# A transformer block on one core: the w2 blocks' loads and stores and the next chunk's head work put in another order

## The chip, the cores and the metric

One core of a Trainium2 chip runs the whole program. The time is the device time of one execution in microseconds (us); the median of three executions is what is compared. TensorE is called PE here, VectorE DVE, ScalarE ACT, GpSimd POOL; SP is the engine whose queue issues nearly all DMAs.

## The reference

A conditioned transformer block over x of shape (2, 2048, 576), 16 heads of 36, hidden width 2304:

```python
mod = swish(c) @ w_mod + b_mod                     # shift, scale, gate, twice
xn  = ln(x) * (1 + sc_msa) + sh_msa
q, k, v = heads(xn @ w_qkv + b_qkv);  q = ln(q, g_q);  k = ln(k, g_k)
o   = softmax(q k^T * HD**-0.5) v
x   = x + g_msa * (o @ w_proj + b_proj)
xn2 = ln(x) * (1 + sc_mlp) + sh_mlp
x   = x + g_mlp * (gelu(xn2 @ w1 + b1) @ w2 + b2)
```

## The kernel before, in words

Matrix products in full precision are built from f16 halves: a value is cut into a high half and the rest, and three products are added.

**Attention** goes in eight groups (batch row x four heads), each in 16 units (head x chunk of 512 queries), each unit in eight steps of 256 keys. In a step PE makes the scores, ACT the exponential (L770), PE the sums over v. The loop of each engine is written out by hand, so every engine has a fixed order, and semaphores tie them together. At step 6 ACT copies the sums of the unit before out of PSUM (`keep_sums`, L734), and SP's `store_sums` writes them to DRAM with four DMAs.

**The last group** (group 7) has no next group's q and k to prepare; in its place it prepares the second half of the program. In units 1 to 9 DVE turns w2 into seven mixed blocks of halves for a fast matrix product: `vector_blocks` takes the nine pairs of w2 rows one by one; at step 0 three mixes (L1621 to L1623), at step 2 two high halves (L1628, L1629), at steps 4 and 6 the two low halves (L1632, L1634). SP's `sync_blocks` loads the rows of a pair (`w2_in`, two buffers) and stores the halves (`w2_parts`, two buffers). Each of its parts counts in `w2_step`, four per pair. In the same units the sums of the first chunk are made into the projection's input: for each of five slices k, SP's `load_sums` brings the sums and the inverse denominators, DVE adds and multiplies (`add_o` L1814, `multiply_o` L1818), ACT cuts the high half (`high_o` L1740, after step 7 of units 1, 3, 4, 5, 7), DVE the low half (`low_o` L1823). In units 9 to 12 PE projects the four tiles of chunk 0 (L2032), each from the second on after DVE's `gate_part` of the one before. SP's `sync_early` issues the loads for all that: in unit 0 the first head sums and the projection weights, in unit 1 x, the gates and b1, in unit 8 the first four ring blocks.

**The second half** goes over eight chunks of 512 tokens. A ring of four slots holds weight blocks, 12 per chunk, which `load_block` fetches in order as slots come free. For chunk J PE runs `up` (the hidden stage, L2080 and L2073: 18 tiles of 128 hidden features, four PSUM banks), then `project(J + 1)` (L2051), then `down(J)` (L2123). In the hidden stage ACT makes the gelu of each tile (L1769), DVE's `hidden` mixes and halves each pair of tiles (six instructions, L1927 to L1935) and ACT's `high` cuts their high halves. The same head work for chunk J + 1 lies in the stage too: `add_o`, `multiply_o`, `high_o`, `low_o`, for k = 0 and 1 ahead of the first gelu, for k = 2 to 4 between the nine pairs (adds after pairs 1, 2 and 4, the last `low_o` after pair 5; pairs are counted from 0). `project(J + 1)` waits for all five `low_o`. Two slots (k % 2) hold the head data, so `load_sums` of k waits for the `low_o` of k - 2.

```python
pe.wait_ge(self.olo_ready, KC * (J + 1))    # project: all five low_o of its chunk
if k >= 2:
    sp.wait_ge(self.olo_ready, J * KC + k - 1)   # load_sums: its slot is free
```

Of the kernel before, what the change touches and what calls it, by code (L numbers as in the profile page):

```python
# [6 lines left out]
F32 = mybir.dt.float32  # L7
# [352 lines left out]
def attention_mlp(nc, keep, place, x, c, w_mod, b_mod, w_qkv, b_qkv, g_q, g_k, b2, sums_dram, den_dram, rden_dram, mods_dram, out, halves,  # L360
# [3 lines left out]
    with ExitStack() as ctx:  # L364
# [122 lines left out]
        def _(sp):  # L487
# [61 lines left out]
            def unit(G, u):  # L549
# [36 lines left out]
                if G == GROUPS - 1:  # L586
                    rest.sync_blocks(sp, u)
# [8 lines left out]
                if G == GROUPS - 1:  # L596
                    if u == 0:
                        sp.wait_ge(w_stored, 32 * SLICES + 32)
                    rest.sync_early(sp, u)
                if r is not None:  # L600
# [823 lines left out]
class Mlp:  # L1424
# [19 lines left out]
    ADD_AT, LOW_AT = {1: 2, 2: 3, 4: 4}, {0: 1, 2: 2, 3: 3, 5: 4}  # L1444
    TURN_WITH = {2: (0, 1), 3: (2, 3), 4: (4,)}

    def __init__(self, nc, ctx, keep, place, ps, ends, x, sums_dram, den_dram, rden_dram, out, halves, b1, w2, gates_dram):
# [26 lines left out]
        self.w2_in = sb("w2_in", [P, 2, 4, HALF], F32, 75520)  # L1474
        self.w2_mix = sb("w2_mix", [P, 5, HALF], F32, 176384)
        self.w2_parts = sb("w2_parts", [P, 2, 2, 7, HALF], F16, 182144)
# [115 lines left out]
    def sync_blocks(self, sp, u):  # L1592
        if u < PAIRS:
            if u == 0:
                sp.wait_ge(self.ends.scores_ready, (self.UNITS_DONE - UNITS) * STEPS)
            else:
                sp.wait_ge(self.w2_step, 4 * u - 3)
# [3 lines left out]
        j = u - 2  # L1601
        if 0 <= j < PAIRS:
            sp.wait_ge(self.w2_step, min(4 * j + 6, 4 * PAIRS))
            for half in range(2):
                sp.dma_start(self.halves.w2[:, :, j, half, :].rearrange("m p n -> p m n"), self.w2_parts[:, j % 2, half, :, :]).then_inc(self.w2_stored, 16)

    def vector_blocks(self, dve, u, s):
# [5 lines left out]
        w, mix = self.w2_in[:, j % 2, :, :], self.w2_mix  # L1613
        hi, lo = self.w2_parts[:, j % 2, 0, :, :], self.w2_parts[:, j % 2, 1, :, :]
        if s == 0:
# [3 lines left out]
            else:  # L1619
                dve.wait_ge(self.w2_step, 4 * j)  # L1620
# [3 lines left out]
        if s == 2:  # L1624
            if j >= 2:
                dve.wait_ge(self.w2_stored, 32 * j - 32)
# [6 lines left out]
        if s == 6:  # L1633
# [36 lines left out]
    def sync(self, sp):  # L1670
# [11 lines left out]
        for J in range(self.CHUNKS):  # L1682
# [3 lines left out]
            if more:  # L1686
                self.load_sums(sp, J + 1, (2, 3))
                self.load_x(sp, J + 1)
            self.load_block(sp, J, 4)
            if more:  # L1690
                self.load_sums(sp, J + 1, (4,))
            self.load_block(sp, J, 5)
# [69 lines left out]
    def scalar(self, act):  # L1762
# [28 lines left out]
        for J in range(self.CHUNKS):  # L1791
            more = J + 1 < self.CHUNKS
            if more:
                self.high_o(act, J + 1, 0)
                self.high_o(act, J + 1, 1)
# [91 lines left out]
    def vector(self, dve):  # L1887
# [101 lines left out]
        for J in range(self.CHUNKS):  # L1989
            more = J + 1 < self.CHUNKS  # L1990
            if more:
# [206 lines left out]
```

## Time and profile before

| what | value |
|---|---|
| time, median of 3 (lowest to highest) | 2616.91 us (2614.14 to 2617.39) |
| profiled execution | 2614.14 us |
| its span, first to last instruction | 2612.3 us |
| mean granted clock of PE | 0.996 |
| PE, DVE, ACT busy | 98%, 70%, 62% |
| chain that ended last | PE 92%, DVE 2%, SP queue 2%, DMA 2%, ACT 1% |

All times in rows are counted from the start of the span. "Busy" is the time in which an engine executes, waits not counted; "idle before" is what an engine stood before an instruction, with what ended the wait. A matmul group L1200 is a score, L1217 a sum over v.

### The profile page before, as it was taken

To read this page: it belongs to the slowest core of one execution; us is meant where nothing else is said; L and a number is where in the kernel's file an instruction comes from. 1 tells how busy PE (TensorE), PEld (TensorE's weight loads), DVE (VectorE), ACT (ScalarE), POOL (GpSimd) and SP (SyncE) were. 2 spreads that over 40 slices of the span, in tenths; PEclk is the share of its full clock that TensorE was granted. 3 is DMA by queue.
4 is the path that set the end of the run, shared out by engine and by line. 5 is a ranking of instruction groups with operands and counts; after the bars stand their busy time and mean duration, and the time that the engine had idled before them with its cause. 6 is when DMAs were issued, how large, how long until landed. Compare 5 with 4: busy or idle time off the path is not lost.

```text
span 2612.3 us, 41790 instructions
## 1 busy us (share of the span) xinstructions
PE 2564.1 (98%) x15388; PEld 1276.5 (49%) x15388; DVE 1828.2 (70%) x2927; ACT 1618.6 (62%) x2396; POOL 470.3 (18%) x339
## 2 busy tenths in 40 slices
PE   6999999999999999999999989999999999999999
PEld 3444444444444444444444324347566574756656
DVE  8788887788888788888777754175655657475653
ACT  4787787778777788787777766652433425243331
POOL 2532332222222222222222100101001010100100
PEclk9999999999999999999999999999999999999999
DMA  7513311223332133333111286145464646546443
GB/s 238 97 37 77 84 33 36 49 66 76 74 64 57 38 76 82 70 77 69 34 33 33 49 240 200 38 152 198 146 220 145 215 151 212 185 142 224 149 146 120
DMA packets 282152, 289.25 MB, mean 111 GB/s; under 512 B 192297, under 2 KB 224495, under 8 KB 269977
## 3 DMA queue, kind: packets, MB, share of 16 engines
q1 hardware_dynamic: 281658, 286.53, 37.8%
q8 instruction: 122, 2.00, 0.3%
q14 instruction: 84, 0.69, 0.1%
q10 hardware_dynamic: 288, 0.04, 0.0%
HBM read 202.66 MB, written 45.04 MB: 95 GB/s over the span
## 4 chain that ended last, share of the span: by engine, by line
PE 92%; DVE 2%; SPq 2%; DMA 2%; ACT 1%; issue 1%; POOL 0%; DVEq 0%; ACTq 0%
PE at_ps L1217 18%; PE at_ps L1200 17%; PE at_ps L2123 14%; PE at_ps L2080 14%; PE at_ps L1254 11%; PE at_ps L1228 8%; PE at_ps L1237 4%; PE at_ps L2051 4%; PE at_ps L2073 1%; PE at_ps L2015 1%; DMA head_den<-at_oT 1%; PE at_ps L2032 1%; PE at_ps L1278 0%; DMA st_wm_first<-in_L_cond_b_mod 0%; SPq L499 0%
## 5 line engine op out<-in xcount | busy, mean ns | idle before, releaser
L770 ACT ACTIVATE at_p<-at_ps 128x1024 f32<-128x1024 f32 x1024 | 1039.5, 1029 | 338.6 <-PE at_ps L1200 335.4
L1217 PE MATMUL at_ps<-at_p,at_v 128*37 128x512 f32 x2304 | 593.4, 595 | 0.0
L951 DVE TENSOR_TENSOR at_rest_of_p<-at_p,at_pr 128x1024 bf16<-128x1024 f32 x448 | 552.9, 1234 | 15.4
L637 POOL TENSOR_TENSOR at_tssq<-at_tssq,power 128x8 f32<-128x8 f32 x112 | 277.6, 2478 | 879.6 <-DVE at_tssq L914 879.0
L2080 PE MATMUL at_ps<-ml_xhi,ml_ring 128*128 128x512 f16 x1296 | 383.4, 380 | 4.3 <-ACT ml_g L1769 4.3
L2123 PE MATMUL at_ps<-ml_ring,ml_hid 128*128 128x288 f16 x3024 | 375.2, 286 | 0.8 <-issue 0.8
L943 DVE CAST at_pr<-at_p 128x1024 fp32r<-128x1024 f32 x448 | 314.8, 703 | 80.1 <-ACT at_p L770 78.6
L1228 PE MATMUL at_ps<-at_pr,at_vr 128*101 128x512 f32 x896 | 365.1, 489 | 1.3 <-DVE at_pr L943 1.2
L2123 PEld LDWEIGHTS at_ps<-ml_ring,ml_hid 128*128 128x128 f16 x3024 | 295.8, 98 | 75.1 <-issue 1.3
L1200 PE MATMUL at_ps<-at_qk_odd 109*64 109x512 f16 (+1 forms) x1658 | 309.7, 382 | 8.0 <-ACT at_p L770 8.0
L1200 PE MATMUL at_ps<-at_qk_even 109*64 109x512 f16 (+1 forms) x1536 | 309.2, 382 | 2.2 <-ACT at_p L770 1.9
L1254 PE MATMUL at_ps<-at_wq,at_xhi 128*128 128x432 f16 x1008 | 295.9, 348 | 0.0
L1200 PEld LDWEIGHTS at_ps<-at_qk_odd 109*64 109x64 f16 (+1 forms) x1658 | 96.6, 107 | 266.4 <-issue 214.8
L2080 PE MATMUL at_ps<-ml_xlo,ml_ring 128*128 128x512 f16 x576 | 218.8, 380 | 0.0
L1200 PEld LDWEIGHTS at_ps<-at_qk_even 109*64 109x64 f16 (+1 forms) x1536 | 92.4, 106 | 243.6 <-issue 197.3
L2080 PEld LDWEIGHTS at_ps<-ml_xhi,ml_ring 128*128 128x128 f16 x1296 | 123.5, 98 | 163.5 <-issue 22.4
L1217 PEld LDWEIGHTS at_ps<-at_p,at_v 128*37 128x37 f32 x2304 | 135.3, 114 | 120.4 <-issue 3.5
L1254 PE MATMUL at_ps<-at_wq,at_xlo 128*128 128x432 f16 (+1 forms) x560 | 193.9, 346 | 0.0
L1228 PEld LDWEIGHTS at_ps<-at_pr,at_vr 128*101 128x101 f32 x896 | 149.8, 167 | 77.8 <-DVE at_pr L943 2.8
L1945 DVE TENSOR_TENSOR ml_part<-ml_part,at_ps 128x576 f32<-128x576 f32 x48 | 36.2, 754 | 206.8 <-PE at_ps L2123 159.4
L1254 PEld LDWEIGHTS at_ps<-at_wq,at_xhi 128*128 128x128 f16 x1008 | 89.6, 98 | 122.1 <-issue 64.7
L927 DVE TENSOR_TENSOR at_tstk<-at_txc,at_tstk 128x144 f16<-128x144 f32 x224 | 59.3, 309 | 126.1 <-ACT at_tstk L718 125.2
(207 smaller groups left out, 2604.3 us busy)
## 6 DMA issues: line engine op xcount, KB each, us to landing
ml_ring<-w_halves SPq DMA_DIRECT2D x56, 1296.0 KB, 5.7
ml_ring<-w_halves SPq DMA_DIRECT2D x32, 1152.0 KB, 8.8
head_sums<-at_oT SPq DMA_DIRECT2D x256, 72.0 KB
ml_held<-head_sums SPq DMA_DIRECT2D x64, 256.0 KB
at_xy<-in_x SPq DMA_DIRECT2D x32, 288.0 KB, 2.9
ml_x<-in_x SPq DMA_DIRECT2D x8, 1152.0 KB, 10.6
w_halves<-ml_w_parts SPq DMA_DIRECT2D x18, 504.0 KB, 5.9
out<-ml_x SPq DMA_DIRECT2D x7, 1152.0 KB, 9.2
```

Of the source, the lines that this page charges most:

```text
L637: pool.tensor_tensor(tssq[:, 1, :], tssq[:, 1, :], keep.power[:, 0:QK], ALU.pow).then_inc(t_rstd, 1)
L770: act.activation(p[:, s % NP, :], ps[:, 2 * (s % 2):2 * (s % 2) + 2, :].rearrange("p a n -> p (a n)"), ACT.Exp).then_inc(exp_done, 1)
L943: nc.vector.tensor_copy(pr[:, n % NZ, :], p[:, s % NP, :]).then_inc(rounded, 1)
L951: nc.vector.tensor_tensor(rest_of_p[:, n % NL, :], p[:, s % NP, :], pr[:, n % NZ, :].bitcast(F32), ALU.subtract).then_inc(low_p_ready, 1)
L1200: last = nc.tensor.matmul(ps[c:c + keys, 2 * (s % 2) + a, :], qk[0:SW, GH + h, key:key + keys], qk[0:SW, h, qc * CH:(qc + 1) * CH], start= ...
L1217: last = nc.tensor.matmul(acc[a * HP:a * HP + RW, bank_of(U)], v32[:, (G % 2) * NT + 2 * s + a, h, :], p[:, s % NP, a * CH:(a + 1) * CH], ...
L1228: last = nc.tensor.matmul(acc[0:VW, bank_of(U)], vr[:, Hh % 2, 2 * k + a, :], pr[:, n % NZ, a * CH:(a + 1) * CH], start=False, stop=False, ...
L1237: last = nc.tensor.matmul(acc[a * HP:a * HP + RW, bank_of(U)], v16[:, Hh % 2, 2 * k + a, :], rest_of_p[:, n % NL, a * CH:(a + 1) * CH], st ...
L1254: last = nc.tensor.matmul(tile_bank(X, 0, 3 * GW), l, rhs[:, g * 3 * GW:(g + 1) * 3 * GW], start=(n == 0), stop=(n == count - 1))
L2051: last = nc.tensor.matmul(self.pair(i)[:, half, :], l, w[:, half * HALF:(half + 1) * HALF], start=(n == 0), stop=(n == len(ops) - 1))
L2080: last = nc.tensor.matmul(self.up_bank(f), w, xs, start=first and n == 0, stop=not first and n == len(ops) - 1)
L2123: last = nc.tensor.matmul(self.m_banks(idx)[:, i, :], h[:, a, t], w[:, j, b, :], start=(j == 0 and n == 0), stop=(j == PAIRS - 1 and n == 2))
```

## The change

In the last attention group: SP's `sync_blocks` is called after `store_sums` and `sync_early` instead of ahead of `store_sums`; inside it, the store of a pair's halves comes in the unit in which they are made, ahead of the load for the next unit, and waits for all four parts of the pair. The halves have one buffer each (`w2_hi`, `w2_lo`) instead of two, so DVE waits at step 2 for the store of the pair before. `w2_in` lies in another place of SBUF, and its first load waits for the last product that reads what lay there. The last low half moves from step 6 to step 4.

In the second half: the head work of k = 0 and 1 is no longer ahead of the first gelu, all five k are spread over the pairs of the stage (adds after pairs 0, 2, 4, 5, 7; `low_o` after 1, 3, 5, 6, 8), and on SP x is loaded first, with the three remaining `load_sums` and ring blocks 4 and 5 alternating.

```diff
@@ -583,8 +583,6 @@
                                            tstk[:, :, :].rearrange("p e n -> p (e n)")).then_inc(t_stored, 16)
                 if U == 0:
                     start.load_words(sp, 0)
-                if G == GROUPS - 1:
-                    rest.sync_blocks(sp, u)
                 if U:
                     store_sums((U - 1) // UNITS, (U - 1) % UNITS)
                 if G == STATS_IN and u >= UNITS // 2:
@@ -597,6 +595,7 @@
                     if u == 0:
                         sp.wait_ge(w_stored, 32 * SLICES + 32)
                     rest.sync_early(sp, u)
+                    rest.sync_blocks(sp, u)
                 if r is not None:
                     sp.wait_ge(n_lo, r + 2)
                     if r + 1 not in (HAT_FIRST[2], NT):
@@ -1441,7 +1440,7 @@
     NORMAL_IN = {10 + i: i for i in range(TPC)}
     TURN_IN = 14
     TURN_AT, AFFINE_AT, LOW_X_AT = ({s: k for k, s in enumerate(at)} for at in ((0, 1, 3, 4, 6), (1, 2, 4, 5, 7), (2, 3, 5, 6)))
-    ADD_AT, LOW_AT = {1: 2, 2: 3, 4: 4}, {0: 1, 2: 2, 3: 3, 5: 4}
+    ADD_AT, LOW_AT = ({j: k for k, j in enumerate(at)} for at in ((0, 2, 4, 5, 7), (1, 3, 5, 6, 8)))
     TURN_WITH = {2: (0, 1), 3: (2, 3), 4: (4,)}
 
     def __init__(self, nc, ctx, keep, place, ps, ends, x, sums_dram, den_dram, rden_dram, out, halves, b1, w2, gates_dram):
@@ -1471,9 +1470,10 @@
         self.mix = sb("mix", [P, 5, CH // 2], F32, 199424)
         self.corner = sb("corner", [P, 2, HALF], F32, 204544)
         self.den = [sb(f"den{b}", [P, 2 * self.DW], F32, 207104) for b in range(B)]
-        self.w2_in = sb("w2_in", [P, 2, 4, HALF], F32, 75520)
-        self.w2_mix = sb("w2_mix", [P, 5, HALF], F32, 176384)
-        self.w2_parts = sb("w2_parts", [P, 2, 2, 7, HALF], F16, 182144)
+        self.w2_in = sb("w2_in", [P, 2, 4, HALF], F32, 176384)
+        self.w2_mix = sb("w2_mix", [P, 5, HALF], F32, 185600)
+        self.w2_hi = sb("w2_hi", [P, 7, HALF], F16, 191360)
+        self.w2_lo = sb("w2_lo", [P, 7, HALF], F16, 195392)
         self.stats = sb("stats", [P, TPC, 2, 6], F32, 209152)
         self.mv = sb("mv", [P, TPC, 2], F32, 209344)
         self.rstd = sb("rstd", [P, 2, TPC], F32, 209376)
@@ -1590,19 +1590,18 @@
         return self.ring[:, n % RING, :]
 
     def sync_blocks(self, sp, u):
+        if 1 <= u <= PAIRS:
+            sp.wait_ge(self.w2_step, 4 * u)
+            for half, part in enumerate((self.w2_hi, self.w2_lo)):
+                sp.dma_start(self.halves.w2[:, :, u - 1, half, :].rearrange("m p n -> p m n"), part[:, :, :]).then_inc(self.w2_stored, 16)
         if u < PAIRS:
             if u == 0:
-                sp.wait_ge(self.ends.scores_ready, (self.UNITS_DONE - UNITS) * STEPS)
-            else:
-                sp.wait_ge(self.w2_step, 4 * u - 3)
+                sp.wait_ge(self.ends.low_p_used, self.ends.all_splits)
+            if u >= 2:
+                sp.wait_ge(self.w2_step, 4 * u - 4)
             for k in range(2):
                 f = u + k * PAIRS
                 sp.dma_start(self.w2_in[:, u % 2, 2 * k:2 * k + 2, :].rearrange("p a n -> p (a n)"), self.w2[f * P:(f + 1) * P, :]).then_inc(self.w2_in_loaded, 16)
-        j = u - 2
-        if 0 <= j < PAIRS:
-            sp.wait_ge(self.w2_step, min(4 * j + 6, 4 * PAIRS))
-            for half in range(2):
-                sp.dma_start(self.halves.w2[:, :, j, half, :].rearrange("m p n -> p m n"), self.w2_parts[:, j % 2, half, :, :]).then_inc(self.w2_stored, 16)
 
     def vector_blocks(self, dve, u, s):
 
@@ -1610,27 +1609,23 @@
         if not 1 <= u <= PAIRS:
             return
         nc, j = self.nc, u - 1
-        w, mix = self.w2_in[:, j % 2, :, :], self.w2_mix
-        hi, lo = self.w2_parts[:, j % 2, 0, :, :], self.w2_parts[:, j % 2, 1, :, :]
+        w, mix, hi, lo = self.w2_in[:, j % 2, :, :], self.w2_mix, self.w2_hi, self.w2_lo
         if s == 0:
             dve.wait_ge(self.w2_in_loaded, 32 * j + 32)
             if j == 0:
                 dve.wait_ge(self.ends.low_p_used, self.ends.all_splits)
-            else:
-                dve.wait_ge(self.w2_step, 4 * j)
             nc.vector.tensor_tensor(mix[:, 0:2, :], w[:, 0:2, :], w[:, 2:4, :], ALU.subtract)
             nc.vector.tensor_tensor(mix[:, 2:4, :], bcast(w[:, 0, :], 1, 2), w[:, 1:4:2, :], ALU.add)
             nc.vector.tensor_tensor(mix[:, 4, :], w[:, 2, :], w[:, 3, :], ALU.add).then_inc(self.w2_step, 1)
         if s == 2:
-            if j >= 2:
-                dve.wait_ge(self.w2_stored, 32 * j - 32)
+            if j:
+                dve.wait_ge(self.w2_stored, 32 * j)
             dve.wait_ge(self.w2_step, 4 * j + 1)
             nc.vector.tensor_scalar(hi[:, 0:5, :], mix[:, :, :], WS, None, ALU.mult)
             nc.vector.tensor_scalar(hi[:, 5:7, :], w[:, 0:4:3, :], WS, None, ALU.mult).then_inc(self.w2_step, 1)
         if s == 4:
             dve.wait_ge(self.w2_step, 4 * j + 2)
             nc.vector.scalar_tensor_tensor(out=lo[:, 0:5, :], in0=mix[:, :, :], scalar=WS, in1=hi[:, 0:5, :], op0=ALU.mult, op1=ALU.subtract).then_inc(self.w2_step, 1)
-        if s == 6:
             nc.vector.scalar_tensor_tensor(out=lo[:, 5:7, :], in0=w[:, 0:4:3, :], scalar=WS, in1=hi[:, 5:7, :], op0=ALU.mult, op1=ALU.subtract).then_inc(self.w2_step, 1)
 
     def load_den(self, sp, b):
@@ -1684,12 +1679,14 @@
             if J:
                 store(J - 1)
             if more:
-                self.load_sums(sp, J + 1, (2, 3))
                 self.load_x(sp, J + 1)
+                self.load_sums(sp, J + 1, (2,))
             self.load_block(sp, J, 4)
             if more:
+                self.load_sums(sp, J + 1, (3,))
+            self.load_block(sp, J, 5)
+            if more:
                 self.load_sums(sp, J + 1, (4,))
-            self.load_block(sp, J, 5)
             if J == 0:
                 self.store_rden(sp, 1)
                 sp.wait_ge(self.rden_stored, 16 * B)
@@ -1790,9 +1787,6 @@
         act.wait_ge(self.w2_stored, 32 * PAIRS)
         for J in range(self.CHUNKS):
             more = J + 1 < self.CHUNKS
-            if more:
-                self.high_o(act, J + 1, 0)
-                self.high_o(act, J + 1, 1)
             for j in range(PAIRS):
                 gelu(J, 2 * j)
                 gelu(J, 2 * j + 1)
@@ -1988,20 +1982,15 @@
         dve.wait_ge(self.w2_stored, 32 * PAIRS)
         for J in range(self.CHUNKS):
             more = J + 1 < self.CHUNKS
-            if more:
-                for k in range(2):
-                    self.add_o(dve, J + 1, k)
-                    self.multiply_o(dve, J + 1, k)
-                self.low_o(dve, J + 1, 0)
             for j in range(PAIRS):
                 hidden(J, j)
                 if J == 0 and j == PAIRS // 2:
                     self.invert_den(dve, 1)
-                if more and j in self.LOW_AT:
-                    self.low_o(dve, J + 1, self.LOW_AT[j])
                 if more and j in self.ADD_AT:
                     self.add_o(dve, J + 1, self.ADD_AT[j])
                     self.multiply_o(dve, J + 1, self.ADD_AT[j])
+                if more and j in self.LOW_AT:
+                    self.low_o(dve, J + 1, self.LOW_AT[j])
             if more:
                 project(J + 1, TPC + TPC * J)
             down(J, more)
```

## Rows read from the trace of the kernel before

**Rows 1.** The page's first part: busy time, share of the span, instructions.

```profile
PE 2564.1 (98%) x15388; PEld 1276.5 (49%) x15388; DVE 1828.2 (70%) x2927; ACT 1618.6 (62%) x2396; POOL 470.3 (18%) x339
```

**Rows 2.** Busy us of PE, PEld, DVE, ACT, POOL; clock, DMA share, GB/s.

```profile
1491.80:1685.20 193.40, 184.90 (x1143) 69.77 (x1143) 77.78 (x116) 139.41 (x152) 6.06 (x13) 0.98 0.52 156
1688.90:1749.70 60.80, 55.45 (x255) 23.33 (x254) 40.94 (x65) 31.53 (x48) 5.47 (x4) 0.97 0.49 165
```

**Rows 3.** The chain that ended last: start, length, what.

```profile
1612.41 3.54 PE at_ps L2032 x28
...
1812.05 5.61 PE at_ps L2080 x26
...
1853.80 5.72 PE at_ps L2080 x26
...
1859.84 5.72 PE at_ps L2080 x26
...
1865.56 13.73 PE at_ps L2051 x112
...
1927.78 5.61 PE at_ps L2080 x26
```

**Rows 4.** Timeline of ACT, last group: start, length, instruction, idle before.

```profile
1512.45 0.62 ACT L1740 CAST ml_ohi<-ml_held 128x512 f16<-128x512 f32 x1 [0.35 <-DVE ml_held L1818]
...
1573.90 0.58 ACT L734 COPY at_oT<-at_ps 101x512 f32<-101x512 f32 x1
...
1584.26 0.58 ACT L734 COPY at_oT<-at_ps 101x512 f32<-101x512 f32 x1
...
1585.64 0.63 ACT L1740 CAST ml_ohi<-ml_held 128x512 f16<-128x512 f32 x1
```

**Rows 5.** DMA issues, 1546 to 1556: KB each, us to landing.

```profile
w_halves<-ml_w_parts SPq DMA_DIRECT2D x2, 504.0 KB, 3.9
ml_w_in<-in_L_cond_w SPq DMA_DIRECT2D x2, 288.0 KB, 3.0
```

**Rows 6.** Timeline of DVE: first and last of eight instructions, w2 block 1.

```profile
1521.60 0.76 DVE L1621 TENSOR_TENSOR ml_w_mix<-ml_w_in 128x576 f32<-128x576 f32 x1 [8.51 <-DMA ml_w_in<-in_L_cond_w]
...
1526.89 0.75 DVE L1634 SCALAR_TENSOR_TENSOR ml_w_parts<-ml_w_in,ml_w_parts 128x576 f16<-128x576 f32 x1
```

**Rows 7.** Timeline of the SP queue: DMA issues.

```profile
1491.84 0.92 SPq L1600 DMA_DIRECT2D ml_w_in<-in_L_cond_w  x2
...
1512.05 0.83 SPq L1600 DMA_DIRECT2D ml_w_in<-in_L_cond_w  x2
...
1836.95 1.15 SPq L1544 DMA_DIRECT2D ml_held<-head_sums  x2
...
1840.97 1.58 SPq L1548 DMA_DIRECT2D ml_held<-head_rden  x2
```

**Rows 8.** Busy time by stretch: ring loads streaming; after PE's hole.

```profile
1602.00:1607.00 5.00, 5.00 (x32) 1.74 (x32) 2.05 (x3) 3.66 (x4) 0.00 (x0) 1.00 1.01 424
...
1706.00:1708.00 2.00, 2.00 (x6) 0.73 (x5) 2.00 (x5) 1.57 (x3) 0.00 (x0) 0.50 0.25 83
```

**Rows 9.** Timeline of PE, first hidden stage.

```profile
1705.24 1.01 PE L2080 MATMUL at_ps<-ml_xhi,ml_ring 128*128 128x512 f16 x2 [4.28 <-ACT ml_g L1769]
```

**Rows 10.** The w2 loads' line (L1600): from issue to landing.

```profile
DMA to landing us min/median/max: 2.8/3.5/9.0
```

**Rows 11.** Timeline of DVE, hidden stages 0 and 1.

```profile
1699.69 0.69 DVE L1814 TENSOR_TENSOR ml_held<-ml_held 128x512 f32<-128x512 f32 x1 [21.06 <-DMA head_den<-at_oT]
...
1847.94 0.69 DVE L1814 TENSOR_TENSOR ml_held<-ml_held 128x512 f32<-128x512 f32 x1
...
1854.82 0.67 DVE L1823 TENSOR_TENSOR ml_olo<-ml_held,ml_ohi 64x512 f16<-64x512 f32 x1
...
1866.32 0.69 DVE L1927 TENSOR_TENSOR ml_mix<-ml_g 128x512 f32<-128x512 f32 x1 [2.34 <-ACT ml_g L1769]
...
1869.07 0.95 DVE L1935 TENSOR_TENSOR ml_hid<-ml_mix,ml_hid 128x768 f16<-128x768 f32 x1
```

## Prediction

> **What bounds the kernel now.** I read the page first: PE is busy for 98% of the span [rows 1], so whatever makes PE stand costs its full length, and work moved between DVE, ACT and the queue costs nothing while PE stays fed. Next came the busy time by stretch [rows 2]: the last attention group loses 8.5 us of 193.4 to PE idling, the first hidden stage 5.35 us of 60.8. Later hidden stages have no hole: 53.5 us from first to last matmul [rows 3]. Then I went through the timelines of ACT, DVE and the SP queue around what the diff moves. The reader is to see in them who waits at the places that get a new order.
>
> **The edits, part one: the w2 blocks in the last group.** Nine blocks of w2 are loaded, mixed, split into halves by DVE and stored, one in each of units 1 to 9, a unit being eight steps, 10.36 us from one copy of the sums to the next [rows 4]. No DVE instruction is added (both `lo` operations move to step 4). What changes is the loop. Before, two blocks of halves lay in SBUF, and the load for the next unit was issued once the block's mixes were done, ahead of `store_sums` (which waits for ACT's copy at step 6). After, a unit's DMAs are: `store_sums`, `sync_early`, then the store of the block just made (waiting for its last `lo`), and behind it the load for the next unit. So each block now needs a closed round: last `lo`, two stores, two loads, landing, seven DVE operations. The wait of step 2 for the store (one buffer of halves) adds nothing to it, as that store is issued ahead of the load for which DVE waits at step 0; nor does the new wait of the first load for the last low product, done before SP comes to it.
>
> Price of a round. Two stores of 504 KB and two loads of 288 KB, 1.58 MB. With the queue quiet a store landed 3.9 us and a load 3.0 us after issue [rows 5]. I take 1.2 us to the first byte, 3.5 us for the stores' bytes, 1.6 us for the loads' and 0.5 us to the signal: 6.8 us. The seven DVE operations took 6.0 us from the first's start to the last's end, with one `low_o` among them [rows 6]: 5.4 us alone, 6.0 with an `add_o` or `low_o`. A round is 12.8 us where a unit has 10.36. In units 2, 4 and 5 SP must first issue `store_sums` and a `load_sums`, seven or eight DMAs (5.6 us for eight [rows 7]), before the block's: there I get 16 to 17 us.
>
> The Trainium skill's page "DMA: Bandwidth & Descriptors" (Queues, rings and completion order) says that an engine takes the descriptors of a ring in their order, so the loads would queue behind the stores. The rows don't settle it, since before has the stores behind the loads. If loads overtook the stores, the landing would be about 4.3 us, each round 2.5 us shorter, and this part about 20 us cheaper: both ends are in my range.
>
> Who waits. In units 1, 3, 4, 5, 7 ACT stands at `high_o` after step 7 until DVE has done `multiply_o`, which is behind the block in DVE's order; queued behind `high_o` are the exponentials that PE's scores and sums live on. Step by step:
> - Block 0 is now loaded in the place where block 1 was: issued at 1512.05 instead of 1491.84 [rows 7], behind the head sums and the projection weights. Block 1 came at 1521.6 [rows 6]; so does block 0 now. Add 5.4 us of block, 0.6 and 0.7 us of head work: the first `high_o` stands at 1528.3, not 1512.45 [rows 4]. Late by 15.8 us.
> - Six rounds later, three plain (12.8) and three with head loads: in unit 2 SP waits for ACT's copy of the sums (1539.9, ACT being late itself) and then issues nine DMAs, 17.3; in unit 4 the same, 16.1; in unit 5 eight issues for k = 4 alone, 15.8. In all 87.6 us, block 6 lands at 1609.2. Add 6.7: the last `high_o` is at 1615.9, not 1585.64 [rows 4]. Late by 30.
> - One plain round, then unit 8, where the four first ring blocks (1152 KB each, 4.7 MB) are issued ahead of the store and load of the block instead of behind them. They stream at 424 GB/s [rows 8]: 11 us more. Block 8 lands near 1645.5, its halves are done at 1650.8, and only then does DVE reach `gate_part` of the first projected tile, for which PE's second projection waits: 1651.6 against 1612.41 [rows 3]. Late by 39.2.
> - PE then starts at half clock. After standing for 4.28 us [rows 9] it ran at a granted clock of 0.50, that is 1.2 GHz instead of 2.4 [rows 8]; the first hidden stage was busy for 55.45 us [rows 2] where 53.5 do [rows 3], so one such fall costs 1.9 us. I charge it once here, as earlier ones vanish in the next wait.
>
> Part one: +41 us. Bounds: the w2 loads of before took 2.8 to 9.0 us from issue [rows 10]. With 2.8 a round falls under a unit and the 15.8 us of block 0 are all that stays; with 9.0 in place of 6.8 each of eight rounds grows by 2.2, together 18: +16 to +59.
>
> **Part two: the head work of the next chunk in the hidden stage.** Removed are `add_o`, `multiply_o`, `high_o` and `low_o` for k = 0 and 1 ahead of the first gelu; all five k are now spread, `low_o` of k = 4 behind the ninth and last `hidden`. The operations are the same in number. PE's projection waits for all five `low_o`. Before, the last one ran at 1854.82, 10.7 us ahead of PE's need at 1865.56, which is why it cost nothing [rows 3, 11]; now it is on the path.
>
> I counted a stage through from its first matmul. PE hands over the gelu inputs of the last three pairs at 41.7, 47.5 and 53.5 us (differences of [rows 3]). Two gelus take 1.3, `hidden` 3.6 (from 1866.32 on in [rows 11]), add and multiply 1.4, the copy on ACT 0.5. Pair 4 has its gelus at 31.2, then 3.6, 1.4 and 0.5: ACT is free at 36.8. Pair 5: gelus 38.1, `hidden` 41.7, add 43.0, `low_o` of k = 2 43.6, and ACT free again then. Pair 6: gelus 44.9, DVE done at 48.5, `low_o` of k = 3 at 49.1, pair 7 at 52.7, add and multiply 1.4: 54.1. `high_o` 0.5 on ACT, and only then the last two gelus (1.3): 55.9. The last `hidden` 3.6 and `low_o` 0.7: 60.2. PE was free at 53.5: a wait of 6.7 us, and 1.9 us of low clock after it. Without the copy ahead of the last gelus it would be the 3.5 us by which `hidden` ends late already [rows 3, 11], plus 0.7: 4.3 us is the lower bound. Upper bound: `load_sums` of k = 4 is issued only after `low_o` of k = 2 (43.6 us) and takes 5.6 us to issue [rows 7], so its last DMA lands about 52 us against 52.7 needed; if it is 3 us late the wait is 10.
> Six chunks (2 to 7, started in stages 1 to 6): 6 x 8.6 = 51.6 us. Other moved loads are covered: x lands some 20 us before its use, and each ring block is issued 20 us or more before PE opens it.
>
> Stage 0 differs. Its 7.3 us over 53.5 come mostly from its first gelu, which two head copies hold up: PE stood 4.28 us for it [rows 9], and the low clock followed. After, gelu starts at once, but DVE can't: its wait at the door of this phase is for the final `store_sums`, until 1699.69 [rows 11], 10.8 us into the stage. From there, by the same count, and with the 2.1 us inversion of the second denominators, the last `low_o` ends at 63.5 us: projection starts there plus 1.9 of clock, against 60.8 [rows 2] before: +4.7. So what the head copies held up comes back as a late tail.
>
> **Sum.** Profiled execution 2614.1 us (span 2612.3 and 1.8 around it), 2.8 below the median of 2616.9. 2614.1 + 41 + 51.6 + 4.7 = 2711 us, 3.7% slower. The last chunk is unchanged.
>
> **Rivals.**
> 1. Only the chunk boundary costs; the w2 rounds hide. Needs a round of at most 10.4 us, a landing near 4 us after the last `lo`, possible only if loads overtake stores. Landings of 3.0 us speak for it, the late start of block 0 (which alone costs 15.8) against. 2614.1 + 56 = 2670 if even that were absorbed. 0.07.
> 2. Only the w2 part costs, the projection wait hides. It would need ACT and DVE to be a whole pair ahead of PE, and the last `hidden` of before ends 4.5 us after PE is through the stage [rows 3, 11]. 2614.1 + 41 - 7 = 2648. 0.03.
> 3. Both cost more: landing near 9 us and head data of k = 4 late. 2614.1 + 59 + 6 x 11.9 + 8 = 2753. 0.08.
> 4. The other side: the copies ahead of the first gelu are what PE waits for, and their removal decides. Place: stage 0, price 7.3 us given back [rows 2]. Against it, later stages have the same copies and no hole on PE [rows 3]. It decides only if the two new waits cost under 7.3 us together: 2607. 0.02.
> Forecast: 0.80.
>
> **How the numbers follow.** The likeliest case gives 2711, its own range 2680 to 2740. Widened to 2664 to 2746, it takes in rival 1 and part of 3. A measurement of this kernel tells 0.2% (5 us) from no change. Faster 0.02, within 0.2% 0.01, slower 0.97.
>
> **What would show it.** In the new profile: DVE's first w2 mix at 1521, not 1503; nine mixes 13 to 17 us apart, the last near 1646, waiting for w2 loads; ACT idle before each `high_o`, over 15 us at the first; the second projection near 1652. In the hidden stage a hole on PE before the projection, 6 to 7 us, released by `ml_olo`, clock 0.5 behind it, seven times; chunks 124 us apart, not the 115.7 of [rows 3]; stage 0 with no hole at its start. Wrong would be: mixes 10.4 us apart, a projection straight behind the last hidden matmul, or head copies that don't hold ACT.

## The result, and the profile after

| what | before | after |
|---|---|---|
| time, median of 4 (lowest to highest) | 2616.5 us (2614.1 to 2617.4) | 2726.8 us (2725.7 to 2728.3) |
| span of the profiled execution | 2612.3 us | 2725.5 us |
| mean granted clock of PE | 0.996 | 0.979 |

The change makes the kernel 4.2% slower: ratio 1.0423, 95% interval 1.0406 to 1.0442. The forecast was 2711 us (2664 to 2746).

First the page of after, its first part. PE is still the bound, but it now stands 139.5 us of the span, where it stood 48.2 before [rows 1]; its busy time is 22 us longer too, for the same number of instructions.

```profile
PE 2586.0 (95%) x15388; PEld 1284.9 (47%) x15388; DVE 1827.4 (67%) x2927; ACT 1615.1 (59%) x2396; POOL 469.8 (17%) x339
```

The busy time by stretch of after: the last attention group from the same start to its end, the first hidden stage, and four short stretches around the projection of the second one (columns as in [rows 2]).

```profile
1491.80:1739.80 248.00, 195.65 (x1150) 73.31 (x1150) 77.70 (x117) 140.98 (x155) 6.05 (x13) 0.89 0.39 122
1742.80:1807.40 64.60, 53.90 (x255) 22.98 (x254) 44.53 (x71) 34.16 (x52) 5.47 (x4) 0.96 0.49 164
1930.00:1932.00 2.00, 0.00 (x0) 0.00 (x0) 2.00 (x4) 0.53 (x1) 0.00 (x0) 0.50 1.00 425
1932.40:1934.00 1.60, 1.60 (x7) 1.03 (x8) 0.00 (x0) 0.00 (x0) 0.00 (x0) 0.50 0.04 13
1934.00:1936.00 2.00, 2.00 (x14) 1.37 (x12) 0.00 (x0) 0.00 (x0) 0.00 (x0) 0.69 0.00 0
1936.00:1938.00 2.00, 2.00 (x19) 1.60 (x17) 0.53 (x1) 0.00 (x0) 0.00 (x0) 1.00 0.00 0
```

The group takes 248.0 us in place of 193.4 [rows 2], 54.6 more: PE's idle time goes from 8.5 to 52.4 us, and its busy time grows by 10.8, at a granted clock of 0.89 and not 0.98. The first hidden stage is 64.6 us and not 60.8, though PE is busy for 1.5 us less in it. Behind the hole of the second stage PE starts at half clock (0.50 from 1932.40 to 1934), and the clock is full again by 1936.

**Part one.** The timeline of DVE in after, the first mix of each of the nine w2 blocks:

```profile
1523.32 0.76 DVE L1617 TENSOR_TENSOR ml_w_mix<-ml_w_in 128x576 f32<-128x576 f32 x1 [27.06 <-DMA ml_w_in<-in_L_cond_w]
...
1537.21 0.76 DVE L1617 TENSOR_TENSOR ml_w_mix<-ml_w_in 128x576 f32<-128x576 f32 x1 [7.24 <-DMA ml_w_in<-in_L_cond_w]
...
1555.97 0.76 DVE L1617 TENSOR_TENSOR ml_w_mix<-ml_w_in 128x576 f32<-128x576 f32 x1 [12.72 <-DMA ml_w_in<-in_L_cond_w]
...
1569.01 0.76 DVE L1617 TENSOR_TENSOR ml_w_mix<-ml_w_in 128x576 f32<-128x576 f32 x1 [6.39 <-ACT at_p L769]
...
1588.40 0.76 DVE L1617 TENSOR_TENSOR ml_w_mix<-ml_w_in 128x576 f32<-128x576 f32 x1 [12.37 <-DMA ml_w_in<-in_L_cond_w]
...
1603.55 0.76 DVE L1617 TENSOR_TENSOR ml_w_mix<-ml_w_in 128x576 f32<-128x576 f32 x1 [8.13 <-DMA ml_w_in<-in_L_cond_w]
...
1618.17 0.76 DVE L1617 TENSOR_TENSOR ml_w_mix<-ml_w_in 128x576 f32<-128x576 f32 x1 [8.57 <-DMA ml_w_in<-in_L_cond_w]
...
1631.18 0.76 DVE L1617 TENSOR_TENSOR ml_w_mix<-ml_w_in 128x576 f32<-128x576 f32 x1 [6.36 <-ACT at_p L769]
...
1657.21 0.76 DVE L1617 TENSOR_TENSOR ml_w_mix<-ml_w_in 128x576 f32<-128x576 f32 x1 [19.99 <-DMA ml_w_in<-in_L_cond_w]
```

They stand 13.0 to 19.4 us apart, 26.0 at the last. Seven of them stand behind a wait for their load. At the two that come 13.0 us after the one before, the wait that ended last was for ACT's exponentials, which are queued behind a head copy; their loads had landed by then, by little: the first was issued from 1563.09 on and took 4.8 us to land. Before, the second mix came at 1521.60 [rows 6]. ACT pays for it at the head copies, here the first and the last of five in its timeline:

```profile
1530.00 0.62 ACT L1737 CAST ml_ohi<-ml_held 128x512 f16<-128x512 f32 x1 [17.08 <-DVE ml_held L1812]
...
1624.86 0.62 ACT L1737 CAST ml_ohi<-ml_held 128x512 f16<-128x512 f32 x1 [7.40 <-DVE ml_held L1812]
```

The same two copies stood at 1512.45 and 1585.64 before [rows 4]: 17.6 and 39.2 us late. On the SP queue of after, the DMAs of one round:

```profile
1529.39 1.19 SPq L1596 DMA_DIRECT2D w_halves<-ml_w_hi  x1
1530.63 0.56 SPq L1596 DMA_DIRECT2D w_halves<-ml_w_lo  x1
1531.23 2.52 SPq L1604 DMA_DIRECT2D ml_w_in<-in_L_cond_w  x2
```

Issuing the two loads behind the two stores holds the queue for 2.52 us (2.5 to 3.8 in seven such rounds, 6.35 behind the ring loads), where it took 0.83 with the queue quiet [rows 7]. Loads land later, too, by the view of their line (median 5.1 us; before, 3.5 [rows 10]):

```profile
DMA to landing us min/median/max: 4.4/5.1/10.1
```

**Part two.** The chain that ended last in after: the second projection of tiles (L2021), then the projections of the chunks (L2040) and the first matmuls of hidden stages (L2069).

```profile
1663.60 6.22 PE at_ps L2021 x28
...
1807.38 16.32 PE at_ps L2040 x112
...
1872.19 5.61 PE at_ps L2069 x26
...
1932.39 15.27 PE at_ps L2040 x112
...
1996.16 5.61 PE at_ps L2069 x26
...
2056.36 16.41 PE at_ps L2040 x112
...
2619.57 5.61 PE at_ps L2069 x26
```

From 1872.19 to 2619.57 are six chunks of 124.6 us; before, one took 115.7 [rows 3]. The projection takes 15.3 to 16.5 us where it took 13.73. The timelines at the end of the second hidden stage, DVE, ACT and PE:

```profile
1924.78 0.68 DVE L1808 TENSOR_TENSOR ml_held<-ml_held 128x512 f32<-128x512 f32 x1
1925.49 0.69 DVE L1812 TENSOR_TENSOR ml_held<-ml_held 128x512 f32<-128x512 f32 x1
1928.04 0.69 DVE L1921 TENSOR_TENSOR ml_mix<-ml_g 128x512 f32<-128x512 f32 x1 [1.85 <-ACT ml_g L1766]
...
1931.66 0.68 DVE L1817 TENSOR_TENSOR ml_olo<-ml_held,ml_ohi 64x512 f16<-64x512 f32 x1
```

```profile
1926.22 0.62 ACT L1737 CAST ml_ohi<-ml_held 128x512 f16<-128x512 f32 x1 [2.57 <-DVE ml_held L1812]
1926.75 1.26 ACT L1766 ACTIVATE ml_g<-at_ps,ml_b1col 128x512 f32<-128x512 f32 x2
```

```profile
1932.39 1.14 PE L2040 MATMUL at_ps<-ml_wp,ml_ohi 128*128 128x288 f16 x4 [6.70 <-DVE ml_olo L1817]
```

Read it backwards: PE stands 6.70 us for the last `low_o`, that stands behind the last `hidden`, `hidden` behind the two gelus, and the gelus behind ACT's head copy, which had stood 2.57 us for DVE's multiply. The waits of after give both parts in three rows (in all, times, longest; the second row counts the last attention group alone):

```profile
DVE ml_w_mix L1617 <- DMA ml_w_in<-in_L_cond_w: 96.1, 7, 27.1
ACT ml_ohi L1737 <- DVE ml_held L1812: 45.1, 5, 17.1
...
PE at_ps L2040 <- DVE ml_olo L1817: 49.5, 7, 9.3
```

### The profile page after: what moved, and what is told of

The parts are those of the page before. It is cut to its first block, busy times and chain, and to the rows that moved or that the text cites. A ratio compares the mean times of both kernels' runs of the same rounds, so it can differ in the third digit from the quotient of the medians.

```text
span 2725.5 us, 41787 instructions
## 1 busy us (share of the span) xinstructions
PE 2586.0 (95%) x15388; PEld 1284.9 (47%) x15388; DVE 1827.4 (67%) x2927; ACT 1615.1 (59%) x2396; POOL 469.8 (17%) x339
## 4 chain that ended last, share of the span: by engine, by line
PE 81%; DVE 9%; SPq 3%; ACT 3%; DMA 2%; issue 2%; POOL 0%; DVEq 0%; ACTq 0%
PE at_ps L1199 16%; PE at_ps L1216 16%; PE at_ps L2112 14%; PE at_ps L1253 10%; PE at_ps L1227 8%; PE at_ps L2069 6%; PE at_ps L2040 4%; PE at_ps L1236 4%; ACT ml_g L1766 2%; DVE ml_hid L1929 1%; DMA ml_w_in<-in_L_cond_w 1%; DVE ml_mix L1921 1%; DVE ml_hid L1927 1%; DVE ml_mix L1922 1%; DVE ml_hid L1925 1%
## 5 line engine op out<-in xcount | busy, mean ns | idle before, releaser
L2069 PE MATMUL at_ps<-ml_xhi,ml_ring 128*128 128x512 f16 x1296 | 382.0, 379 | 0.0
L2069 PE MATMUL at_ps<-ml_xlo,ml_ring 128*128 128x512 f16 x576 | 218.3, 379 | 0.0
L2069 PEld LDWEIGHTS at_ps<-ml_xhi,ml_ring 128*128 128x128 f16 x1296 | 123.4, 98 | 158.1 <-issue 16.2
L1766 ACT ACTIVATE ml_g<-at_ps,ml_b1col 128x512 f32<-128x512 f32 x144 | 91.3, 681 | 155.0 <-PE at_ps L2062 141.8
```

The source lines that it names most:

```text
L1766: act.activation(self.g32[:, n % 2, (f % 2) * CH:(f % 2 + 1) * CH], self.up_bank(f), ACT.Gelu_apprx_tanh, bias=self.b1col[:, f:f + 1], sca ...
L2069: last = nc.tensor.matmul(self.up_bank(f), w, xs, start=first and n == 0, stop=not first and n == len(ops) - 1)
```

## The experiments

Each run is compared with runs of the kernel before on the same chip (2615.3 to 2616.5 us); "after" is the changed kernel, 2726.8 us. The runs were made on three chips, on which the kernel before differs by 1.2 us at most. Three rounds each, five for the small differences of the last group.

### Do the two parts add up?

`e1_part_one`: the diff up to `vector_blocks`, with `ADD_AT`, `LOW_AT`, `sync`, `scalar` and DVE's hidden loop as before. `e2_part_two`: the reverse.

> The kernel before with the change's first part alone (the w2 blocks in the last group); the hidden stage's order is that of before. My theory: the two parts cost by themselves and add up. From the profile of after, the last attention group should end about 53 us later than in before, and nothing behind it should be longer: about 2616.5 + 53 = 2670 us, within 5. Every later hidden stage has no hole on PE, projection length 13.7 us. Rival a (only the chunk boundary costs, what stands in the group is cover for it): within 10 us of 2617. Rival b (the late start of the second half also makes each later stage late): more than 2680.

> The kernel before with the change's second part alone (the head work spread over the pairs of the hidden stage); the w2 blocks are as before. My theory: seven projections wait for the last low half of the head, 6.7 us in stages 1 to 6 with about 2 us of half clock behind each, and stage 0 is about 4 us longer: 2616.5 + 59 = 2676 us, within 5. Rival (the projection's wait is only there because the first part made everything late): no more than 2640.

Measured: 2666.9 us (ratio 1.0194, interval 1.0177 to 1.0211) and 2674.7 us (1.0225, 1.0208 to 1.0242), so +50.8 and +58.6. Together 109.4; the whole change is +110.2. With part one alone each of the seven projections takes 13.73 us again; with part two alone PE's wait for `ml_olo` is 49.5 us in seven, as in after. The parts are independent within 1 us, and both cost.

### What makes the w2 rounds long?

`e3_load_ahead` puts the load first, behind the mixes alone; `e4_loads_first` keeps the wait and turns the order about:

```diff
 # e3, in sync_blocks (the store follows the load)
-            if u >= 2:
-                sp.wait_ge(self.w2_step, 4 * u - 4)
+            else:
+                sp.wait_ge(self.w2_step, 4 * u - 3)
 # e4
         if 1 <= u <= PAIRS:
             sp.wait_ge(self.w2_step, 4 * u)
-            (two stores)
         (two loads)
+            (two stores)
```

In `e3`, as in `e7` and `e12` below, DVE also waits at step 0 for its own last part of the block before, as in the kernel before; in its own order that part is long done.

> The changed kernel, with each w2 load issued ahead of the store and waiting only for the mixes of the block before, not for its last low half. My theory (the closed round last low half, stores, loads, landing, seven operations is longer than a unit): the rounds fall back to a unit, 10.4 to 11.5 us, and of the 53 us of part one about 28 stay: 16 for the late first block and 8 to 11 for the ring loads ahead of block 8. So about 2700 us, range 2690 to 2708. Rival (the place behind the copy of the sums, not the round, sets the pace, as the queue comes to the w2 block only after step 6): within 8 us of the changed kernel's 2727.

> The changed kernel, with the same wait for the last low half, but the two loads issued ahead of the two stores behind it. If the queue serves its DMAs in the order of their issue, a load then lands about 3.5 us sooner, of which 2.3 us count in each round, since the high halves wait for the stores: 7 or 8 rounds x 2.3 = 17 us faster, 2710 us, with loads landing 3 us after issue (median of after: 5.1). If loads overtake stores anyway, the order is of no account: within 4 us of 2727 and the same landing times.

Measured: 2716.0 us (1.0382, 1.0365 to 1.0400) and 2716.7 us (1.0387, 1.0370 to 1.0405), 11 and 10 us under after. The line of the w2 loads in e4:

```profile
L1602 SPq DMA_DIRECT2D ml_w_in<-in_L_cond_w x18: 334/432/1338, 1513.7 to 1632.1; - x18
...
DMA to landing us min/median/max: 2.8/3.9/12.5
```

Ahead of the stores, the loads land 3.9 us after issue, not 5.1, and only the order was changed. So loads behind stores do wait; the rule of the Trainium skill's page "DMA: Bandwidth & Descriptors" (Queues, rings and completion order), by which an engine takes a ring's descriptors in order, agrees with it. The gain is 10 us where I had 17. And e3 misses my range of 2690 to 2708 and the rival's too: opening the round of DVE and queue gave back 11 us, not 27. In e3 five of the eight rounds take 10.3 to 12.8 us (13.0 to 15.1 in after), but the two in which the queue issues head loads behind ACT's copy of the sums, in units 2 and 4, are still 18.1 and 20.4 us (18.8 and 19.4), and that of the ring loads is 27.5 (26.0). So something else holds there.

`e5_ring_behind` and `e6_place_back` change the place of the call alone, `e7_place_and_load` is e3 with the place of e6:

```diff
 # e5
+                    if u == 8:
+                        rest.sync_blocks(sp, u)
                     rest.sync_early(sp, u)
-                    rest.sync_blocks(sp, u)
+                    if u != 8:
+                        rest.sync_blocks(sp, u)
 # e6, e7
+                if G == GROUPS - 1:
+                    rest.sync_blocks(sp, u)
                 if U:
                     store_sums((U - 1) // UNITS, (U - 1) % UNITS)
...
-                    rest.sync_blocks(sp, u)
```

> The changed kernel, with the w2 DMAs of unit 8 issued ahead of the four ring loads (4.7 MB) instead of behind them. My theory: the ring loads stand between the last block's load and its landing for their bytes, and the second projection waits for that block's DVE work; 11 us come back: 2716 us, range 2713 to 2719. Rival (block 8 has room, or something else holds the second projection): within 4 us of 2727.

> The changed kernel, with the w2 DMAs issued ahead of the stores of the sums again, the store still ahead of the load and both behind the last low half. Two theories stand after the load-ahead run, which gave back 11 us of 53. A (my forecast: the round from last low half over stores, loads and landing to the next block is what is too long): block 0 is back at 1503, the head data no longer stand ahead of the w2 DMAs, but each round stays 12.8 us, 8 x 2.4 = 20 us of the 53 stay: about 2694. B (the round that holds is another one: ACT's copy of the sums, behind which the queue waits, then the load, the block, the multiply, the head copy on ACT that waits for it, and from there six more steps to the next copy): it is broken once the queue needn't wait for the copy; under 8 us of the 53 stay, about 2680.

> As e3_load_ahead (load ahead of the store, waiting for the mixes alone), and the w2 DMAs ahead of the stores of the sums, as in before. Neither round is closed now; one buffer of halves each and both low halves at step 4 stay. Both theories: the cost of part one is gone, within 5 us of the run of part two alone, 2675. If the single buffers or the moved low half cost something by themselves, it is above 2680. Theory A has this run about 17 us faster than e6_place_back, theory B within 6 of it.

Measured: e5 2714.4 us (1.0373, 1.0355 to 1.0390), 12.4 under after: the ring loads ahead of block 8 cost what was forecast. e6 2695.1 us (1.0297, 1.0281 to 1.0314), as theory A had it. e7 2683.7 us (1.0256, 1.0239 to 1.0273): 11.4 under e6, between the two theories, and 9 above part two alone, so it misses the 2675 us (within 5) that both theories gave. By its expectation, more than 2680 means that what is left of part one costs something by itself.

Put in a row, from after down to part two alone: 2726.8, minus 12.4 for the ring (e5), minus 19.3 for the rest of the place (e6), minus 11.4 for the load behind store and last `lo` (e7), minus 9.0 for what is left of part one: 2674.7. e3 and e7 open the same round and both give 11. The 19.3 us of the place are two things, by DVE's first mixes of block 0, block 2 and block 8 in e5 and in e6:

```profile
1522.88 0.76 DVE L1620 TENSOR_TENSOR ml_w_mix<-ml_w_in 128x576 f32<-128x576 f32 x1 [27.01 <-DMA ml_w_in<-in_L_cond_w]
...
1556.51 0.76 DVE L1620 TENSOR_TENSOR ml_w_mix<-ml_w_in 128x576 f32<-128x576 f32 x1 [13.46 <-DMA ml_w_in<-in_L_cond_w]
...
1644.18 0.76 DVE L1620 TENSOR_TENSOR ml_w_mix<-ml_w_in 128x576 f32<-128x576 f32 x1 [7.73 <-DMA ml_w_in<-in_L_cond_w]
```

```profile
1504.71 0.76 DVE L1618 TENSOR_TENSOR ml_w_mix<-ml_w_in 128x576 f32<-128x576 f32 x1 [7.84 <-ACT at_p L770]
...
1540.75 0.76 DVE L1618 TENSOR_TENSOR ml_w_mix<-ml_w_in 128x576 f32<-128x576 f32 x1 [8.36 <-DMA ml_w_in<-in_L_cond_w]
...
1625.62 0.76 DVE L1618 TENSOR_TENSOR ml_w_mix<-ml_w_in 128x576 f32<-128x576 f32 x1 [7.72 <-ACT at_p L770]
```

Block 0 is 18.2 us earlier in e6, and block 8 is 18.6 us earlier. On the way 7.5 us of the start are lost in the first round (21.6 us in place of 14.1), so 10.7 are left at block 1. The two rounds of units 2 and 4 give 8.4: 19.5 and 18.2 us in e5, 14.4 and 14.9 in e6. The other five are alike within 0.3 us.

What makes those two rounds long is seen in e3, here the load of unit 2 in the SP queue and the mix that waits for it:

```profile
1547.33 1.72 SPq L1600 DMA_DIRECT2D ml_w_in<-in_L_cond_w  x2
```

```profile
1553.93 0.76 DVE L1619 TENSOR_TENSOR ml_w_mix<-ml_w_in 128x576 f32<-128x576 f32 x1 [11.07 <-DMA ml_w_in<-in_L_cond_w]
```

Behind `store_sums`, a w2 load goes out only after ACT's copy of the sums; ACT had stood at the head copy for the block before, and from there to the next copy of the sums it took 10.5 us (1530.00 to 1540.45 in after). In e3 this load went out 4.3 us after the stores of the sums began and behind five head loads, and DVE stood 11.07 us for it: that round runs over ACT, queue, DVE and back to ACT, and the wait for the last `lo` is not in it.

What are the 9 us? In e7 the store still waits for the `lo` of its own unit, and `store_sums` and the head loads queue behind it. `e12_store_last` puts that store behind them:

```diff
+                    if u == 8:
+                        rest.store_blocks(sp, u)
                     rest.sync_early(sp, u)
+                    if u != 8:
+                        rest.store_blocks(sp, u)
```

> As e7_place_and_load, which was 9 us above the run of part two alone, with the store of a pair's halves (and its wait for the last low half made in the same unit) issued behind the stores of the sums and the head loads; in unit 8 ahead of the ring loads. The w2 load stays in front. My theory: the 9 us are this wait, which holds back the stores of the sums and the head loads queued behind it (in unit 4 the head data of k = 3 were issued at 1560.77 and not 1554.59, and DVE stood 6.9 us for them). They go: 2677 us, at most 2679. Rival (one buffer of halves and the moved low half are what costs): within 2 us of 2683.7.

Measured: 2689.1 us (1.0281, 1.0264 to 1.0298), 5.4 slower than e7. That theory fell, and so did its rival (within 2 us of e7). The waits of e12:

```profile
ACT ml_ohi L1746 <- DVE ml_held L1821: 112.1, 39, 12.3
...
DVE ml_w_hi L1633 <- DMA w_halves<-ml_w_lo: 28.6, 7, 10.1
```

With the store last, DVE stands 28.6 us at step 2 for the only buffer of halves, where it stood 5.1 us in e7 and 2.5 in before; ACT's longest wait at a head copy is 12.3 us, and it was 6.1 in the last group of e7. So one buffer leaves a choice between two waits: store early, and the queue stands for `lo`; store late, and DVE stands for the store. With two buffers, before could store two units later and had hardly any of either. The 9 us arise in three rounds of e7, from block 1 to 2, 4 to 5 and 5 to 6: 14.8, 16.2 and 12.5 us, against 11.5, 12.4 and 9.5 with part two alone. How they divide between the queue and the buffer stays open; two buffers in e12's order weren't tried.

### What makes the hole before the projection 6.7 us?

`e8_copy_behind_gelu`, in `scalar`:

```diff
                 gelu(J, 2 * j)
                 gelu(J, 2 * j + 1)
+                if more and j == PAIRS - 1:
+                    self.high_o(act, J + 1, KC - 1)
                 high(J, j)
-                if more and j in self.ADD_AT:
+                if more and j in self.ADD_AT and self.ADD_AT[j] < KC - 1:
```

> The changed kernel, with the last head copy on ACT (k = 4) issued behind the two gelus of the last pair instead of ahead of them. My theory: that copy holds up the last gelus, as it waits for DVE's multiply; the hole on PE before the projection shrinks from 6.7 to 5.0 to 5.6 us, seven times: 8 to 13 us faster, 2714 to 2719 us. Rival (DVE alone, with its six operations of the last pair behind the multiply, sets the end of the last low half): hole above 6.3 us, within 4 us of 2727.

Measured: 2713.3 us (1.0365, 1.0348 to 1.0382), 13.5 under after, 0.7 us below the expected range. The hole of the second stage in e8's timeline of PE:

```profile
1928.85 1.10 PE L2042 MATMUL at_ps<-ml_wp,ml_ohi 128*128 128x288 f16 x4 [5.11 <-DVE ml_olo L1819]
```

5.11 and not 6.70: the copy ahead of the gelus is 1.6 us of the hole, and in all seven PE waits 38.0 us for `ml_olo`, not 49.5. A chunk is 1.7 us shorter (122.8, mean of six).

### Two places where before itself stands

Two waits of before are not touched by the change: DVE at the door of the second half until 1699.69 [rows 11], and the issue of the b1 columns. The columns' two DMAs, 4.5 KB each, hold the SP queue for 9.2 us in unit 1; they stand behind the loads of x (1152 KB) and of the gates (1728 KB).

```profile
1516.89 9.22 SPq L1659 DMA_DIRECT2D ml_b1col<-in_L_cond_b  x2
```

```diff
 # e9, ahead of store_sums; the loads leave sync_early
+                if U == GROUPS * UNITS - 1:
+                    sp.wait_ge(oT_stored, OS * (U - 1 + OT))
+                    sp.wait_ge(rest.xt_ready, KC)
+                    rest.load_sums(sp, 1, (0, 1))
 # e10, in sync_early, ahead of the b1 loads
+        if u == 10:
```

> The kernel before, with one edit: in the last unit the seven... nine DMAs that load the head data of chunk 1 (k = 0, 1) are issued ahead of the stores of the sums instead of behind them, behind a wait for the stores they read. In before the final stores of the sums were issued at 1692.67, 3.0 us after ACT's copy, behind those loads, and DVE stood at the door of the second half until 1699.69. My theory: the final stores now go at 1689.9 with a quiet queue, DVE starts near 1693.5, the first gelu near 1698 and PE's hole of 4.28 us with the half clock behind it is gone: 5 to 7 us faster than before, about 2610.5. Rival (DVE's door opens no earlier, or the time comes back as a later wait in the stage, as DVE has some 45 us of work in it): within 2 us of 2616.5.

> The kernel before, with one edit: the two DMAs of the b1 columns, whose issue holds the queue for 9.2 us in unit 1, are issued in unit 10. My theory: ACT's waits of 1.30 and 4.48 us for the stores of the sums in units 2 and 3 go, and with them some of the waits at the head copies: 4 to 8 us faster than before, about 2610.5. Rival (ACT has that much room before PE needs its exponentials): within 2 us of 2616.5.

> The kernel before with both edits of e9 and e10. They are 180 us apart and touch different waits, so they should add: about 12 us faster than before, 2604.5, range 2601 to 2609. If only one of the theories holds: about 2610.

Measured: e9 2611.1 us (0.9981, 0.9972 to 0.9990), e10 2612.1 us (0.9986, 0.9977 to 0.9995), both together 2607.0 us (0.9962, 0.9948 to 0.9975). These are small steps, 0.4% at most, but each interval lies below 1. The last copy of the sums and the first head copy in ACT's timeline of e9:

```profile
1695.04 0.58 ACT L738 COPY at_oT<-at_ps 101x512 f32<-101x512 f32 x1 [4.06 <-DMA head_den<-at_oT]
...
1700.25 0.62 ACT L1741 CAST ml_ohi<-ml_held 128x512 f16<-128x512 f32 x1 [4.63 <-DVE ml_held L1819]
```

From the one to the other are 5.2 us; before, it was 12.1 (1689.08 to 1701.22). PE's hole of 4.28 us [rows 9] is gone. DVE's door opened at 1698.34, not near 1693.5 as expected: the last copy now waits 4.06 us for the stores of the unit before. In e10 ACT's second wait for the stores of the sums is 2.90 us and not 4.48, but the first stays at 1.36 (1.30 before), so the b1 issue was only a part of it: the gain is at the lower end. In unit 10, with nothing large ahead of them, the same two DMAs are issued in 1.05 us:

```profile
1623.44 1.05 SPq L1660 DMA_DIRECT2D ml_b1col<-in_L_cond_b  x2
```

So the 9.2 us are not what these DMAs cost by themselves, but what they cost behind 2.9 MB that were still to be moved. The two add: 5.2 + 4.1 = 9.3 expected from the single runs, 9.2 measured. e11 is 0.4% faster than the kernel before.

## Why the prediction was nearly right, step by step

- **Both parts cost, and add.** Held: 50.8 + 58.6 = 109.4 of 110.2. Rivals 1 and 2 needed one of them to hide; neither does. Rival 4 saw that the first hidden stage would lose its hole at the start, and it did, but the tail took more.
- **Part one, +41: mis-sized, it is +51.** Block 0 landed at 1523.3, not 1521.6, and the first head copy was 17.6 us late, not 15.8. The six rounds behind it took 94.9 us, not 87.6: three plain rounds 13.9, 13.0 and 14.6 against my 12.8, the two in which the queue waits for ACT's copy 18.8 and 19.4 against 17.3 and 16.1, and that of unit 5 15.1 against 15.8. My 6.8 us from last `lo` to landing held nothing for a queue that stands while it issues, and loads behind stores take 2.5 us and more to issue. It is a sum of assumed pieces: no run shows the 1.2 us to the first byte or the 0.5 us to the signal; in the first round of after it was 7.8 us from the last `lo` (done at 1529.37) to the next mix (1537.21). The unit of the ring loads took 26.0 us where 12.8 and 11 gave 24. So the second projection is 51.2 us late and not 39.2. From there to the end of the group are 76.2 us where it was 72.8, with PE busy throughout: the half clock behind this wait cost 3.4 us, where I had 1.9.
- **Where part one lies.** The price was put on the late block 0, the round of last `lo`, stores, loads and landing, the head loads ahead of it, and the ring loads. The runs bear out all four. The row of runs from after downwards gives 12 us to the ring (11 in the sum), 19 to the rest of the place, of which about 11 are the earlier start and 8 the rounds of units 2 and 4, and 11 to the round by itself, for which I had 20 in e6's expectation. About 9 us belong to what is left, the single buffers, the moved low half and the store's wait. The prediction put nothing on them, and in after DVE indeed doesn't stand at step 2; they come to light only when the round is opened. What e3's expectation missed is that the rounds behind ACT's copy stay long when only the load is moved.
- **Loads behind stores wait.** Taken from the sum, not shown by the rows of before; e4 shows it. The alternative in the prediction, with a part 20 us cheaper, is out; turning the order gave 10.
- **Part two, 6 x 8.6 + 4.7 = 56.3: it is 58.6 (e2).** The hole was forecast at 6.7 us and is 6.70, and the chain is the one counted out, step by step within 0.2 us. e8 tests one link of it, ACT's copy ahead of the last gelus: the count put 2.4 us on it, and it is 1.6. A chunk is 8.8 us longer: 6.7 and 2.2 of half clock (the mean of seven projections, 15.9, against 13.73), where I had 1.9. Stage 0 costs 6.2 us from its first matmul to the next stage's, not 4.7: its projection starts at 64.6 us and not 63.5, and takes 2.6 us more than 13.73, where I had 1.9.
- **Sum.** 15.8 us short. By the two profiled executions the first hidden stage starts 53.9 us later (1742.80 against 1688.90), 12.9 more than 41; stage 0 adds 6.2, 1.5 more than 4.7; six chunks add 53.0, 1.4 more than 51.6. The medians divide it otherwise: 9.8 for part one, 2.3 for part two, 2.4 because the sum started from an execution that far under the median of before, and about 1 that the two runs leave over.

## What to carry to other kernels

Where one queue serves a block's loads, its stores and other work that waits for a busy engine, follow the whole loop through every engine that the queue waits for: the closed round that is seen first (buffer, store, load) was worth 11 us here, and the place in the queue 31: 12 behind the ring loads, about 11 by the late start and 8 behind another engine's wait. A second buffer lets a store leave late without anybody waiting for it; here its loss is part of the last 9 us. Work that must be ready at the end of a stage belongs a pair earlier, and a copy that waits for another engine goes behind, not ahead of, the work that the stage's end waits for.

## What the runs showed of the hardware that was not expected

- The issue of two loads took the queue 0.83 us when it was quiet, 2.5 to 3.8 us behind two stores of 504 KB, and one store behind four ring loads of 1152 KB took 7.7 us in e3. The next one, a store of 72 KB, still took 3.7 us there; with the queue quiet it takes 0.3.
- The same two DMAs of 4.5 KB each (b1, one element at a time) took 9.2 us to issue behind 1152 and 1728 KB of other loads, and 1.05 us in a quiet queue (e10). So small transfers can stand at issue for the large ones ahead of them. Whether transfers of single elements stand longer there than others was not tried.
- The projection behind an equal hole of 6.7 us took 15.3 us in one chunk and 16.4 in the next, in turn, through all six, and likewise in e2; behind e8's 5.1 us it took 15.6 to 15.8 us each time. Why wasn't tried.
